# Fused attention, layer norm and routed experts: the expert choice cut in three, stack loads moved, all head copies on ScalarE

## The chip, the cores and the metric

One core of one Trainium2 chip runs the whole program. The metric is the device time of one execution in microseconds (us). TensorE is called PE here, VectorE DVE, ScalarE ACT, GpSimd POOL and SyncE SP, as in the profile. SP computes nothing: it issues transfers.

## The reference

The input is 16 sequences ("batches") of 512 tokens of 128 features, in float32. Each goes through a latent attention with 16 heads, a layer norm, a mixture of 8 experts of which each token takes 2, and a second layer norm.

```
Q = (x @ Wq.T).reshape(b, t, 16, 8);  latent_k = x @ Wk_down.T;  latent_v = x @ Wv_down.T
logits = einsum(einsum(Q, q_to_latent), latent_k) / sqrt(64), masked causally
attn   = softmax(logits);  heads = einsum(attn @ latent_v, v_up)
x = layernorm(x + heads @ Wout.T)
top_logits, sel = top_k(x @ w_gate, 2);  probs = softmax(top_logits)
y = (silu(x @ w1[e]) * (x @ w3[e])) @ w2[e]         for each expert e
x = layernorm(x + sum over the 2 chosen experts of probs * y)
```

## The kernel before, in words

The program has two stages. The first takes the 16 batches through attention and the choice of experts; the second, from 767 us on, runs 144 "jobs", each of which takes 128 rows of one expert through its two layers.

**Steps, quads, units.** The first stage is a loop over steps b (`over_batches`, each engine with its own `step`), written out in full. A step has four quads g of four heads, and a quad has ten units k on PE and ACT; DVE and POOL go by five places m or v for the same ten. I write (g, k) for a unit, and (g, m) for a place, which answers to units 2m and 2m+1. A unit on PE is half a bank of scores for the row maxima (`max_bank`, `mask_bank`, banks `maxs`), and half of the scores themselves (`score_unit`, bank `score`). ACT takes each score half through an exponential into `probs` (L972), DVE reduces each pair of `maxs` halves (`max_unit`, L1195), and POOL clears the future in each pair of `probs` halves (L584). In units 4, 5, 7 and 9 PE also multiplies the probabilities of the quad before with the values (`attend`, L765) into the one bank `attn`. When a quad's heads stand in `attn`, they are copied to `heads_out`, and SP stores them.

There are two `maxs` banks: PE may write the bank of place m only when DVE has reduced place m-2. There is one `attn` bank: the first `attend` of a quad waits for the copy of the quad before.

**Pipeline over steps.** While step b computes the scores of batch b, it projects batch b+2 (`far`): q and k are cut in three bfloat16 parts (`qk_parts`), stored to DRAM by SP (`store_part`), and loaded back as `q_stack` and `k_stack` by ACT's own queue (`load_stack`, L944, two transfers of 384 KB each; it waits for the stores). The maxima of batch b+2's first quad are begun in quad 3 of step b, so at (3, 0) PE waits for both stacks. Step b also finishes batch b-1 (`prev`): SP loads denominators and numerators back (`load_heads`), DVE inverts (`invert_denominators`, L1274), SP stores and loads the reciprocals (`store_recip`), POOL multiplies (`normalize_heads`, L612) and PE projects at (3, 7) (`project_out`, L808). And it chooses the experts of batch b-2 (`done`): PE makes the logits at (1, 5), DVE chooses (`choose_largest`, `choose_index`, `choose_mark`), PE counts ranks (`count_ranks`, L791), DVE places rows and shares (`rank`, `place_rows`, `place_shares`), and POOL scatters 8 groups of rows to DRAM (`scatter`, L627).

**Order.** Nothing schedules at run time. Each engine goes through its list of instructions in the order of the code, and waits on semaphores; the conditions on `(g, k)` and `(g, m)` set the places. An instruction that waits holds back all behind it on its engine.

## Time and profile before

| | us |
|---|---|
| median of three runs | 1074.1 (1072.29 to 1075.88) |
| the profiled execution | 1076.56 |
| its span | 1074.8 |
| first exponential of batch 0, of batch 2, of batch 14 | 74.84, 162.90, 684.17 |
| first matmul of the jobs | 767.04 |
| mean granted clock of PE | 0.911 |

The profile is one execution. Its own time is the span and 1.8 us around it; it is 2.5 us above the median. Of the span, 75 us fill the pipeline, 692 us are the 16 batches, and 308 us are the jobs. Batches 2 to 13 are alike in work and take 521.3 us, 43.4 us each.

### The profile page before, as it was taken

To read this page: it belongs to the slowest core of one execution; us is meant where nothing else is said; L and a number is where in the kernel's file an instruction comes from. 1 tells how busy PE (TensorE), PEld (TensorE's weight loads), DVE (VectorE), ACT (ScalarE), POOL (GpSimd) and SP (SyncE) were. 2 spreads that over 40 slices of the span, in tenths; PEclk is the share of its full clock that TensorE was granted. 3 is DMA by queue.
4 is the path that set the end of the run, shared out by engine and by line. 5 is a ranking of instruction groups with operands and counts; after the bars stand their busy time and mean duration, and the time that the engine had idled before them with its cause. 6 is when DMAs were issued, how large, how long until landed. Compare 5 with 4: busy or idle time off the path is not lost.

```text
span 1074.8 us, 23478 instructions
## 1 busy us (share of the span) xinstructions
PE 885.3 (82%) x7527; PEld 455.5 (42%) x7527; DVE 732.5 (68%) x1788; ACT 614.5 (57%) x1371; POOL 547.2 (51%) x714
## 2 busy tenths in 40 slices
PE   3568888889898888898988988888799999999870
PEld 1233334344343443343443434432366556666540
DVE  2475768887878788868887788765365645557753
ACT  1115657566566575655765666557455545555865
POOL 3103333564646545646465465464365775557642
PEclk9857989999889899988998989888999999999985
DMA  4435259364463554635636445111322332226545
GB/s 111 100 76 128 88 117 263 111 158 128 114 142 123 132 144 118 155 106 125 150 124 137 124 115 142 58 62 57 104 82 67 85 105 83 80 73 185 159 125 156
DMA packets 123446, 126.71 MB, mean 118 GB/s; under 512 B 22940, under 2 KB 103330, under 8 KB 120256
## 3 DMA queue, kind: packets, MB, share of 16 engines
q1 hardware_dynamic: 110528, 83.11, 26.9%
q10 hardware_dynamic: 4096, 25.17, 12.3%
q0 software_dynamic: 8704, 16.93, 4.7%
q8 instruction: 65, 1.06, 0.4%
q14 instruction: 53, 0.43, 0.1%
HBM read 59.66 MB, written 65.75 MB: 117 GB/s over the span
## 4 chain that ended last, share of the span: by engine, by line
PE 50%; DVE 11%; DMA 11%; ACT 9%; POOL 8%; issue 7%; SPq 3%; ACTq 1%; DVEq 0%; POOLq 0%
PE attn L765 10%; PE maxs L888 9%; DVE part_max L1195 7%; PE maxs L713 5%; PE score L906 5%; ACT probs L972 4%; PE score L688 4%; PE misc L830 4%; POOL expert_rows L627 3%; DMA denom<-heads 3%; DMA heads<-heads_out 3%; POOL probs L584 2%; PE maxs L899 2%; PE misc L808 2%; DMA parts_k<-k_parts 2%
## 5 line engine op out<-in xcount | busy, mean ns | idle before, releaser
L972 ACT ACTIVATE probs<-score 128x512 f32<-128x512 f32 x640 | 364.3, 598 | 269.2 <-PE score L688 257.4
L1195 DVE TENSOR_REDUCE part_max<-maxs 128x8 f32<-128x1024 f32 x320 | 386.9, 1219 | 151.4 <-PE maxs L740 148.1
L584 POOL TENSOR_SCALAR_AFFINE_SELECT probs<-probs 128x512 f32<-128x512 f32 (+1 forms) x320 | 175.6, 549 | 337.1 <-ACT probs L972 335.3
L688 PE MATMUL score<-q_stack,k_stack 51*128 51x512 bf16 (+3 forms) x1024 | 255.5, 318 | 28.3 <-ACT probs L972 22.2
L713 PE MATMUL maxs<-k_stack,q_stack 48*128 48x512 bf16 (+3 forms) x1024 | 226.2, 325 | 48.1 <-DVE part_max L1195 33.8
L765 PE MATMUL attn<-probs,v_aug 128*32 128x512 f32 (+3 forms) x2048 | 215.1, 496 | 3.7 <-DVE heads_out L1304 2.1
L653 POOL DMA_INDIRECT expert_results<-q_stack,res_to x144 | 141.8, 985 | 104.6 <-issue 53.1
L713 PEld LDWEIGHTS maxs<-k_stack,q_stack 48*128 48x128 bf16 x1024 | 73.7, 98 | 213.8 <-issue 116.3
L738 PE MATMUL maxs<-ahead,rows_of 64*128 64x256 bf16 (+1 forms) x640 | 159.9, 270 | 0.0
L888 PE MATMUL maxs<-w,k_stack 128*128 x288 | 154.2, 618 | 1.1 <-ACT k_stack L1024 1.0
L627 POOL DMA_INDIRECT expert_rows<-image,row_i x128 | 126.2, 986 | 26.2 <-issue 25.0
L740 PE MATMUL maxs<-ahead,rows_of 64*128 64x128 bf16 (+1 forms) x640 | 131.5, 216 | 0.0
L688 PEld LDWEIGHTS score<-q_stack,k_stack 51*128 51x128 bf16 x1024 | 70.8, 95 | 83.4 <-ACT probs L972 73.5
L1028 ACT ACTIVATE k_stack<-maxs 128x256 f32<-128x256 f32 x144 | 55.2, 383 | 64.0 <-PE maxs L888 63.8
L906 PE MATMUL score<-w2s,k_stack 128*128 x576 | 90.6, 281 | 0.0
L1366 DVE TENSOR_TENSOR k_stack<-k_stack,maxs 128x256 f32<-128x256 f32 x144 | 60.5, 420 | 38.4 <-ACT k_stack L1028 36.9
L906 PEld LDWEIGHTS score<-w2s,k_stack 128*128 128x128 f32 x576 | 77.6, 196 | 1.4 <-issue 1.2
L1034 ACT ACTIVATE q_stack<-score,rows 128x128 f32<-128x128 f32 x144 | 52.8, 368 | 43.0 <-PE score L906 40.4
L899 PEld LDWEIGHTS maxs<-ident,k_stack 128*128 128x128 f32 x288 | 40.8, 144 | 81.8 <-issue 42.5
L740 PEld LDWEIGHTS maxs<-ahead,rows_of 64*128 64x128 bf16 x640 | 63.0, 103 | 25.1 <-issue 7.9
L1363 DVE CAST res_to<-rows 128x1 uint32<-128x1 f32 x144 | 21.8, 151 | 71.6 <-PE maxs L888 67.8
L738 PEld LDWEIGHTS maxs<-ahead,rows_of 64*128 64x128 bf16 x640 | 60.9, 100 | 6.0 <-issue 2.4
(159 smaller groups left out, 1063.8 us busy)
## 6 DMA issues: line engine op xcount, KB each, us to landing
heads<-heads_out SPq DMA_DIRECT2D x64, 256.0 KB
q_stack<-parts_q ACTq DMA_DIRECT2D x32, 384.0 KB, 5.5
k_stack<-parts_k ACTq DMA_DIRECT2D x32, 384.0 KB, 6.6
rows<-expert_rows SPq DMA_DIRECT2D x144, 65.0 KB
probs<-expert_results SPq DMA_DIRECT2D x32, 256.0 KB, 3.5
parts_q<-q_parts SPq DMA_DIRECT2D x16, 384.0 KB, 2.5
parts_k<-k_parts SPq DMA_DIRECT2D x16, 384.0 KB, 2.5
x<-_attn_hidden_states_dram SPq DMA_DIRECT2D x16, 256.0 KB, 3.1
```

The lines of the kernel that those rows point to most:

```text
L584: pool.affine_select(out=blocks, in_=blocks, compare_op=ALU.is_ge, fill=0.0, base=0, pattern=pattern, channel_multiplier=-1).then_inc(s_tr ...
L627: pool.indirect_dma_start(out=xs_dram, out_offset=bass.IndirectOffsetOnAxis(ap=row_i[:, i, j:j + 1], axis=0), in_=image[:, i, j, :], in_of ...
L653: pool.indirect_dma_start(out=y_dram, out_offset=bass.IndirectOffsetOnAxis(ap=res_to[:, u:u + 1], axis=0), in_=res[:, u, :], in_offset=Non ...
L688: return pe.matmul(bank[:, c0:c0 + T - P * j], ks[lo:lo + R, HP * g + pr, P * j:P * j + P], qs[lo:lo + R, HP * g + pr, P * j:T], start=sta ...
L713: pe.matmul(bank[:, c0:c0 + P * (i + 1)], qs[lo:lo + MAX_ROW, HP * g + pr, P * i:P * i + P], ks[lo:lo + MAX_ROW, HP * g + pr, 0:P * (i + 1 ...
L738: pe.matmul(cols, rows_of[lo:lo + HALF, 0], ahead[lo:lo + HALF, 0:n], start=False, stop=True, skip_group_check=True)
L740: last = pe.matmul(cols[:, :, HALF:P], rows_of[lo:lo + HALF, 1], ahead[lo:lo + HALF, 0:n, 0:HALF], start=False, stop=True, skip_group_chec ...
L765: last = pe.matmul(attn[CT * q:CT * (q + 1), P * j:T], v_aug[:, b.buf, v0:v0 + CT], src, start=j == 0, stop=j == TT - 1)
L888: pe.matmul(psH[:, v, :], rowsT[:, n % TR, :], w13[:, bass.ds(expert[n], 1), :].rearrange("p o f -> p (o f)"), start=True, stop=True).then ...
L906: last = pe.matmul(psY[:, v, 0:E], hidT[:, v, c, :], w2_rows[:, :, c, :].rearrange("p o e -> p (o e)"), start=c == 0, stop=c == FC - 1)
L972: act.activation(probs[:, g % 2, k, :], score[:, k % 2], ACT.Exp).then_inc(s_exp, 1)
L1195: dve.tensor_reduce(part_max[:, kind, :, at:at + 4], maxs[:, (g * MB + m) % 2].rearrange("p c (i t) -> p c i t", t=P), AX.X, ALU.max)\
```

## The change

Seven things are moved. No arithmetic is changed.

1. The heads of quads 1 and 3 are copied from `attn` by ACT in unit 1, as those of quads 0 and 2 are; DVE copied them after the maxima of place 0. The last batch's last quad is copied by ACT ahead of a table load.
2. ACT issues the q stack's loads at (1, 7) (was (1, 4)) and the k stack's at (1, 9) (was (2, 0)), beside PE's `attend`.
3. The choice on DVE is cut in three: `choose_largest` stays at (1, 2), `choose_index` moves to (1, 3), `choose_mark` to (1, 4).
4. PE counts ranks at (2, 3) (was (1, 9)); ACT makes the odds at (2, 0) (was (1, 8)).
5. On DVE `rank`, `place_rows` and `place_shares` stand at (2, 1), (2, 2), (2, 3) (were (2, 0), and twice (2, 1)), and `invert_denominators` at (2, 4) (was (2, 2)).
6. POOL's 8 scatters begin at its slot 14 of 20, not 12; the last two fall into the first two slots of the next step.
7. SP stores the first chunk's 8 padding blocks at the end of step 14, not within step 15.

```
@@ sync: step
-                if b.num == B - 1:
-                    sp.wait_ge(s_padi, 1)
-                    for x in range(X):
-                        store_padding(0, x)
                 if b.exists:
                     store_heads(b, 0)
...
+                if b.num == B - 2:
+                    sp.wait_ge(s_padi, 1)
+                    for x in range(X):
+                        store_padding(0, x)
@@ gpsimd: clear_future
-                    place = TRI * g + v - (TRI * QUADS - TT * TOP)
-                    if place >= 0 and done.exists:
-                        scatter(done, place)
+                    slot = TRI * g + v
+                    if slot >= FIRST_SCATTER and done.exists:
+                        scatter(done, slot - FIRST_SCATTER)
+                    if slot < TT * TOP - (TRI * QUADS - FIRST_SCATTER) and late.exists:
+                        scatter(late, TRI * QUADS - FIRST_SCATTER + slot)
@@ tensor: small
-                if (g, k) == (1, 9) and done.exists:
+                if (g, k) == (2, 3) and done.exists:
                     count_ranks(done)
@@ scalar: step
-                        if (g, k) in ((1, 4), (2, 0)) and far.exists:
-                            load_stack(far, g - 1)
-                        if ob.exists and k == 1 and og % 2 == 0:
+                        if (g, k) in ((1, 7), (1, 9)) and far.exists:
+                            load_stack(far, int(k == 9))
+                        if ob.exists and k == 1:
                             act.wait_ge(s_pv, quad(ob, og) + 1)
...
-                        if (g, k) == (1, 8) and done.exists:
+                        if (g, k) == (2, 0) and done.exists:
                             make_odds(done)
...
+            act.wait_ge(s_pv, quad(LAST, QUADS - 1) + 1)
+            act.activation(heads_out[:, QUADS - 1], attn[:], ACT.Copy).then_inc(s_oc, 1)
             act.preload_act_table(ACT.Silu)
@@ vector: step
-                        if ob.exists and m == 0 and og % 2 == 1:
-                            dve.wait_ge(s_pv, quad(ob, og) + 1)
-                            dve.tensor_copy(heads_out[:, og], attn[:]).then_inc(s_oc, 1)
...
                         if (g, m) == (1, 2) and done.exists:
                             choose_largest(done)
+                        if (g, m) == (1, 3) and done.exists:
                             choose_index(done)
+                        if (g, m) == (1, 4) and done.exists:
                             choose_mark(done)
-                        if (g, m) == (2, 0) and done.exists:
+                        if (g, m) == (2, 1) and done.exists:
                             rank(done)
-                        if (g, m) == (2, 1) and done.exists:
+                        if (g, m) == (2, 2) and done.exists:
                             place_rows(done)
+                        if (g, m) == (2, 3) and done.exists:
                             place_shares(done)
-                        if (g, m) == (2, 2) and prev.exists:
+                        if (g, m) == (2, 4) and prev.exists:
                             invert_denominators(prev)
```

On ACT, in quad 1 and the first two units of quad 2 of a step with all its work, the program of before has these rows (the exponentials are `probs<-score`, the two `DMA` rows are the stack loads):

```order
107 L972 ACTIVATE probs<-score 128x512 x3
108 L949 ACTIVATE xT<-misc 128x512
109 L972 ACTIVATE probs<-score 128x512
110 L944 DMA q_stack<-parts_q 48x4096 x2
111 L972 ACTIVATE probs<-score 128x512 x4
112 L954 ACTIVATE odds<-gap 128x4
113 L972 ACTIVATE probs<-score 128x512 x2
114 L944 DMA k_stack<-parts_k 48x4096 x2
115 L972 ACTIVATE probs<-score 128x512
116 L1002 ACTIVATE heads_out<-attn 128x512
```

The changed program has these at the same place:

```order
117 L976 ACTIVATE probs<-score 128x512
118 L1006 ACTIVATE heads_out<-attn 128x512
119 L976 ACTIVATE probs<-score 128x512 x2
120 L953 ACTIVATE xT<-misc 128x512
121 L976 ACTIVATE probs<-score 128x512 x4
122 L948 DMA q_stack<-parts_q 48x4096 x2
123 L976 ACTIVATE probs<-score 128x512 x2
124 L948 DMA k_stack<-parts_k 48x4096 x2
125 L976 ACTIVATE probs<-score 128x512
126 L958 ACTIVATE odds<-gap 128x4
127 L976 ACTIVATE probs<-score 128x512
128 L1006 ACTIVATE heads_out<-attn 128x512
```

A copy of heads now stands after the second exponential of quad 1; the q load stands three exponentials further down, the k load one further up, with only two exponentials between them, and the odds behind both.

On DVE, from the maxima of (1, 3) to the reciprocal, the program of before has the whole choice in one block ahead of row 130, and behind it:

```order
130 L1195 TENSOR_REDUCE part_max<-maxs 128x2x4 x3
131 L1159 TENSOR_TENSOR row_of<-misc,next_row 128x32
132 L1162 TENSOR_TENSOR next_row<-next_row,misc 128x8
133 L1195 TENSOR_REDUCE part_max<-maxs 128x2x4
134 L1168 TENSOR_TENSOR picked<-row_of,chosen_bf 128x4x8 x2
135 L1171 TENSOR_REDUCE row_f<-picked 128x8
...
142 L1195 TENSOR_REDUCE part_max<-maxs 128x2x4
143 L1274 RECIPROCAL rden<-denom 128x64
144 L1195 TENSOR_REDUCE part_max<-maxs 128x2x4 x2
```

The changed program has these from the same place on:

```order
121 L1201 TENSOR_REDUCE part_max<-maxs 128x2x4 x2
122 L1165 TENSOR_TENSOR row_of<-misc,next_row 128x32
123 L1168 TENSOR_TENSOR next_row<-next_row,misc 128x8
124 L1201 TENSOR_REDUCE part_max<-maxs 128x2x4
125 L1174 TENSOR_TENSOR picked<-row_of,chosen_bf 128x4x8 x2
126 L1177 TENSOR_REDUCE row_f<-picked 128x8
127 L1201 TENSOR_REDUCE part_max<-maxs 128x2x4
...
134 L1201 TENSOR_REDUCE part_max<-maxs 128x2x4
135 L1280 RECIPROCAL rden<-denom 128x64
136 L1353 TENSOR_REDUCE row_max<-part_max 128x16
```

The small operations stand between the reductions one at a time, and the reciprocal, which waits for a transfer, has no reduction of this quad behind it any more; the combination of the row maxima is next.

## Rows read from the trace of the kernel before

**Rows 1.** Busy time by stretch: window, length, PE, PEld, DVE, ACT, POOL, PEclk, DMA share, GB/s.

```profile
74.84:118.60 43.76, 36.69 (x324) 15.48 (x322) 26.99 (x30) 25.75 (x49) 13.12 (x22) 0.80 0.36 92
...
421.30:466.23 44.93, 38.76 (x388) 18.18 (x389) 33.98 (x71) 27.14 (x54) 23.11 (x33) 0.89 0.50 128
466.23:509.52 43.29, 37.85 (x392) 17.35 (x390) 35.25 (x73) 27.15 (x53) 23.45 (x34) 0.92 0.50 126
509.52:550.75 41.23, 34.90 (x392) 17.04 (x390) 34.81 (x74) 27.14 (x54) 23.40 (x33) 1.00 0.53 138
```

**Rows 2.** Waits of batches 2 to 13 (total us, times, longest us).

```profile
PE maxs L713 <- DVE part_max L1195: 23.7, 40, 2.1
...
PE misc L791 <- DVE chosen_bf L1149: 8.7, 12, 0.7
PE misc L808 <- POOL headsT L612: 8.0, 7, 1.2
...
DVE rden L1274 <- DMA denom<-heads: 5.4, 5, 1.6
```

**Rows 3.** DVE and PE in batch 8, from (1, 2) to (3, 4).

```profile
437.43 1.22 DVE L1195 TENSOR_REDUCE part_max<-maxs 128x8 f32<-128x1024 f32 x1 [1.38 <-PE maxs L740]
...
449.83 0.55 DVE L1274 RECIPROCAL rden<-denom 128x64 f32<-128x64 f32 x1 [1.11 <-DMA denom<-heads]
...
451.61 0.37 PE L713 MATMUL maxs<-k_stack,q_stack 48*128 48x512 bf16 x1 [1.62 <-DVE part_max L1195]
...
454.52 0.60 PE L713 MATMUL maxs<-k_stack,q_stack 48*128 48x512 bf16 x1 [0.66 <-DVE part_max L1195]
```

**Rows 4.** ACT and its queue (ACTq) in batch 8, (1, 3) to (2, 1).

```profile
435.12 0.31 ACTq L944 DMA_DIRECT2D q_stack<-parts_q  x1
...
438.55 1.08 ACT L972 ACTIVATE probs<-score 128x512 f32<-128x512 f32 x2 [0.60 <-PE score L688]
...
442.60 0.78 ACTq L944 DMA_DIRECT2D k_stack<-parts_k  x2
443.44 0.60 ACT L972 ACTIVATE probs<-score 128x512 f32<-128x512 f32 x1 [0.34 <-issue]
443.93 0.59 ACT L1002 ACTIVATE heads_out<-attn 128x512 f32<-128x512 f32 x1
```

**Rows 5.** DMA issues with us to landing: one at 435.7, one at 53.0.

```profile
parts_k<-k_parts SPq DMA_DIRECT2D x1, 128.0 KB, 6.7
...
parts_k<-k_parts SPq DMA_DIRECT2D x1, 128.0 KB, 1.7
```

**Rows 6.** Step -1: the stack loads' first issue, and PE waiting for the last.

```profile
53.28 0.79 ACTq L944 DMA_DIRECT2D q_stack<-parts_q  x2
...
64.97 0.61 PE L713 MATMUL maxs<-k_stack,q_stack 48*128 48x512 bf16 x2 [0.89 <-DMA k_stack<-parts_k]
```

**Rows 7.** ACT in batches 0 and 1, at (2, 1).

```profile
98.48 0.60 ACT L972 ACTIVATE probs<-score 128x512 f32<-128x512 f32 x1 [2.27 <-DMA parts_k<-k_parts]
...
142.26 0.60 ACT L972 ACTIVATE probs<-score 128x512 f32<-128x512 f32 x1 [3.24 <-issue]
```

**Rows 8.** POOL in batch 10, the multiplication of the heads.

```profile
544.54 1.28 POOL L612 TENSOR_TENSOR headsT<-numer,rden_all 128x512 f32<-128x512 f32 x1
```

**Rows 9.** SP in batch 10 (two rows) and in batch 15.

```profile
537.45 0.33 SPq L413 DMA_DIRECT2D recip<-rden  x1
540.38 0.51 SPq L416 DMA_DIRECT2D rden_all<-recip  x1
...
748.53 8.04 SPq L431 DMA_DIRECT2D expert_rows<-padding  x8
```

**Rows 10.** PE in batches 14 and 15, at (3, 7).

```profile
719.75 1.57 PE L808 MATMUL misc<-woutT,headsT 128*128 128x128 f32 x8 [2.64 <-POOL headsT L612]
...
757.92 0.98 PE L808 MATMUL misc<-woutT,headsT 128*128 128x128 f32 x3 [2.83 <-POOL headsT L612]
```

**Rows 11.** ACT ahead of the jobs.

```profile
763.81 1.28 ACT L1056 ACT_TABLE_LOAD   x1
```

More of the change, by code:

```diff
@@ L526, in _ @@
                 sp.wait_ge(s_o[u], 16 * len(range(u, B, RB)))
+        FIRST_SCATTER = 14
         @block.gpsimd
@@ L565, in step @@
             def step(b):
-                prev, far, done = b.plus(-1), b.plus(2), b.plus(-2)
+                prev, far, done, late = b.plus(-1), b.plus(2), b.plus(-2), b.plus(-3)
                 if isinstance(b.num, int) and 0 < far.num < STACK:
@@ L1393, in shift_of @@
                                          in1=rstd2[:, lo:hi], op0=ALU.mult, op1=ALU.mult).then_inc(s_sh, 1)
-            dve.wait_ge(s_pv, quad(LAST, QUADS - 1) + 1)
-            dve.tensor_copy(heads_out[:, QUADS - 1], attn[:]).then_inc(s_oc, 1)
             for n in range(JOBS + 1):
```

## The prediction

> **What bounds the kernel now.** I read the trace by batch first. [Rows 1] give one batch a row: the window, its length, and PE's granted clock near the end. Batches 8, 9 and 10 issue the same work, yet take 44.93, 43.29 and 41.23 us. The clock tells them apart: 0.89, 0.92 and 1.00 of full speed, that is about 10, 7 and 0 us of the batch at 1.2 GHz and the rest at 2.4. No engine is full: in batch 10 PE is busy 34.9 of 41.2 us and DVE 34.8. The twelve full batches, 2 to 13, take 521.3 us together (684.17 less 162.90), 43.44 each, so batch 10 is what a batch costs when PE's clock stays up.
>
> Then the waits of those batches [rows 2]. PE waits 23.7 us for DVE's maxima, 8.7 us in 12 waits for the chosen experts (0.72 each time), and 8.0 us in 7 waits for the multiplied heads. DVE itself waits 5.4 us in 5 waits for the denominators; everything it has left to do in the quad waits too. [Rows 3] show that in batch 8: DVE stands 1.11 us for the transfer, PE stands 1.62 us at (3, 0) because its bank has not been reduced, and 0.66 us more at (3, 4). This is the last thing that PE does before its clock falls; the same pattern is in the other long batches, 11 and 13. In batch 9 the clock falls at (2, 0) instead, right behind the wait for the chosen experts. So two idle stretches of PE matter twice: by themselves, and by the clock that goes down after them.
>
> From the maxima of place (1, 2) to those of (3, 0), 437.4 to 454.5 in batch 8 [rows 3], DVE has nothing but work and that one wait, 17.1 us less 1.1, so 16 us of work. PE can't pass it by more than two places. So in this stretch DVE sets the end, and moving its small operations about changes when PE waits, not how long the stretch is.
>
> **The change part by part, per batch.**
>
> The *wait for the chosen experts* goes: the ranks are counted at (2, 3), four units later, and the choice is finished about one reduction after where it was. Worth 0.72 us to PE, but PE then meets DVE's pace at (2, 2) and (2, 4), so I count it as nothing in batch 10 and only as a lower chance of the slow clock.
>
> The *denominators* can no longer stop DVE's maxima: 5.4 us over the twelve batches, 0.45 a batch. They also come sooner. They wait for the stores of the heads, which are queued behind the q load: a 128 KB store of k parts, issued at 435.7 just behind it, lands 6.7 us later, where one issued at 53.0 ahead of it took 1.7 [rows 5]. With the q load four microseconds later the stores go first.
>
> The Trainium skill, in "DMA: Bandwidth & Descriptors", on queues, rings and completion order, says that each DMA engine takes turns between the queues that have work, a packet at a time. By an even share the store would need about twice its time alone, 3.4 us; the trace has 6.7, so here the loads go nearly first, and the measured row is what I use.
>
> *ACT's copies* cost 0.59 us each [rows 4], and about 0.5 us of ACT's time when exponentials stand on both sides. In quad 3 ACT's wait for PE covers it (PE waits for DVE at (3, 4) in any case). In quad 1 nothing does: ACT runs without a gap from (0, 9) to (1, 4), and the fifth score of the quad waits for the third exponential. PE loses about 0.4 us there, less than a copy, and hands it to the DVE stretch that follows. DVE's two copies fell where DVE has slack (quad 1, place 0, ahead of its 1.38 us wait for PE, [rows 3]) or behind the reduction that PE waits for (quad 3), so I give it 0.1. If the cover in quad 3 fails, that is 0.4 more. Bounds: a gain of 0.1 to a loss of 0.8 us; I take a loss of 0.3.
>
> *Loads of stacks.* Issuing k at (2, 0) holds up the next exponential by 0.34 us [rows 4]; at (1, 7) and (1, 9) ACT has waits of 0.60 us and more around. Worth up to 0.3, mostly DVE's time; I count 0. But when do they land? Now the q load has its own 7 us and k the next 7. The only place where all four go together is step -1: first issue 53.28, PE released at 64.97, 11.7 us [rows 6]. In batch 8 the new q issue stands at about 439.5 (the second exponential of the row at 438.55, plus 0.4), so the stacks are there at 451.2. PE could be at (3, 0) at about 449.3 (it ended its attend at 450.0 and gains 0.7). So PE waits there for the stacks, up to 1.9 us, nearly as long as it did for DVE. As long as DVE is the bound, this costs only what goes past the end of DVE's own work, 0 to 0.4 us; I take 0.2. What it does to the clock is the open question.
>
> *Reciprocals.* The inversion ends some 2.2 us later relative to the row maxima. From the recip store to the next issue SP takes 1.5 to 2.9 us (2.93 in batch 10, [rows 9]), and the load behind it some 3.3. In batch 10 the inversion would end at 539.65, so the reciprocals land between 544.5 and 545.9; the multiplication starts at 544.54 now [rows 8], held by POOL's scatters. Two scatters fewer (about 1 us each) stand ahead of it, but it can't use that. So the 8.0 us stay, and may grow by up to 1 us a batch; I take 0.1.
>
> The *odds* (0.2 us on ACT) and the two late scatters (in POOL's quad 0, where it is busy less than half) are hidden by those engines' waits; without that cover, 0.2 us.
>
> *Clock.* Batch 9 is 2.1 us longer than batch 10 and batch 8 is 3.7, of which about 1.1 is the denominators. So one fall of the clock costs 2 to 2.6 us, and every full batch but one has one. The fall at (2, 0) should be rare, since its wait is gone and the counting falls where PE is ahead; the one at (3, 3) may stay through the late stacks. I take half the batches with one fall, at 2.6: 1.3 a batch.
>
> Sum for a full batch: 41.2 (batch 10) + 0.3 + 0.2 + 0.1 + 1.3 = 43.1, against 43.44: 0.3 saved, 12 times, 4 us.
>
> *Batches 0 and 1.* ACT stood 2.27 us at (2, 1) until the k parts had landed, and 3.24 us in batch 1, where its queue stood at the same place [rows 7]. The clock is at 0.80 in batch 0 [rows 1]. Now the store lands before the q load is issued, and the wait at (1, 9) finds it done. 5.5 us of waits less about 1.5 for later stacks, and a microsecond of clock: 5 us.
>
> *Batches 14 and 15.* No loads. At (3, 7) PE waits 2.64 and 2.83 us for the multiplied heads [rows 10], which POOL reaches after five scatters, now three. 2 us and 1 us back, and 1 us of clock in batch 14, since the choice's wait goes: 4 us in all.
>
> *Padding.* SP spends 8.04 us on it in batch 15 [rows 9], ahead of the stores of heads and of the first loads of jobs. These come 5 us sooner, but PE starts the jobs at 767.04 after the last heads' copy, and rows are there by then. Worth 0.
>
> *The start of the jobs.* ACT now copies the last heads and only then loads its table, 1.28 us [rows 11], which lay in a wait. The first rows' copies follow behind: +0.6 us. The Trainium skill, in "ScalarE: Activation LUTs", on what the table load costs, adds a drain of 1.38 us behind it, which would make this term 2.0; the rows show ACT at work again without one being visible, so the sum keeps 0.6.
>
> Total: 4 + 5 + 4 - 0.6 = 12.4 us off the profiled 1076.6, hence 1064.2; the median of the three runs lies 2.5 below the profiled one, so **1062 us**.
>
> **The rivals.**
>
> *The clock stays up (all steps as wished).* The stacks land by 450.5 because two pairs overlap better than in step -1, and PE's waits are spread too thin to bring the clock down. Then a full batch takes 41.8, 1.6 less than now: 19 + 9 - 0.6 = 28 us, 1046. For it: the biggest single waits go. Against it: the loads' total time is the same.
>
> *The stacks come late and the clock falls each time (slower).* The q load is issued 4 us later, so the stacks come about 1.6 us later than now while PE is there 0.7 us sooner. If PE stands more than some 1.6 us at (3, 0), as in batch 8 today, the clock falls in every batch at (3, 3): 41.8 + 2.6 = 44.4, 1.0 more than now in each of twelve; and if DVE's reduction of (3, 0) is also held 0.4 us, 44.8. That is 16 us lost against 8.4 won: 1082. At 44.1 a batch it comes out even. Numerators and denominators, now in the same stretch as the q load, speak for it.
>
> The Trainium skill's page "TensorE: Matmul & The Clock Gate", in its part on the clock gate, says that PE idle for long goes to 1.2 GHz until it has been busy again; by that it is the length of one idle stretch that counts, which speaks against this change if one stretch of 1.9 us stays. The trace agrees that the fall follows such a stretch [rows 3].
>
> *DVE is the bound and nothing moves in a full batch.* The falls of the clock only change place: 43.4 again. Then only the edges win: 8.4 us, 1066.
>
> *The copies on ACT cost 0.8.* ACT is not covered in quad 3 either: 5 us on top of the forecast, 1067.
>
> **How the numbers follow.** The forecast (about half the batches without a fall) gets 0.42, and 1062; its own range is 1055 to 1069. The clock staying up 0.23 (1040 to 1052). Nothing moves, or dear copies, 0.18 (1063 to 1071). Late stacks 0.17 (1072 to 1085). A measurement of this kernel tells from no change about 0.3%, 3.2 us. Slower, above 1077.3: 0.11 out of the last case. Same, 1070.9 to 1077.3: 0.11, from the last case's lower part and the edges of the third. Faster: 0.78. The range that leaves out 2 in 10 runs from 1042 to 1075.
>
> **What would show it right or wrong.** No wait of PE for the chosen experts and none of DVE for the denominators; ACT's wait in batches 0 and 1 gone. A wait of PE for the k stack at (3, 0) of 1 to 2 us in most batches (absent: first rival; over 2: second). The granted clock of full batches by row, 1.00 in about half. The 128 KB store landing in about 2 us, and the q load in 7 or more. Quad 1 longer by 0.4 us, from 10.0 us. The wait for the multiplied heads about as it was in full batches, and shorter in 14 and 15. I would be wrong by most if PE's clock answers to something other than these stretches, since 1.3 us a batch, 16 in all, hang on it.

## The result, and the profile after

The changed kernel takes 1093.5 us (median of four runs, 1093.16 to 1100.74) against 1073.6 of the kernel before in the same session (1072.29 to 1075.88). The ratio is 1.0199, 95% interval 1.0153 to 1.0245: it is slower, where the forecast was 1062 and faster. The profiled execution took 1093.3 us, its span is 1091.6, 16.8 more than before.

The batches of the changed kernel, by the view of [rows 1] (batches 0, 8, 9, 10, then 14 and 15):

```profile
75.84:118.46 42.62, 37.03 (x324) 15.37 (x322) 26.34 (x29) 26.03 (x49) 13.10 (x22) 0.80 0.38 94
...
425.91:470.20 44.29, 37.69 (x392) 17.26 (x390) 33.11 (x71) 27.81 (x56) 23.33 (x33) 0.92 0.50 131
470.20:514.12 43.92, 37.82 (x392) 17.36 (x390) 33.19 (x71) 27.80 (x55) 23.30 (x33) 0.92 0.49 129
514.12:559.53 45.41, 40.36 (x392) 18.27 (x390) 32.89 (x71) 27.81 (x55) 23.31 (x33) 0.85 0.49 128
691.46:733.71 42.25, 35.52 (x335) 14.22 (x332) 27.84 (x72) 25.11 (x49) 21.24 (x32) 0.84 0.18 57
733.71:776.21 42.50, 39.57 (x226) 11.34 (x226) 12.98 (x58) 24.03 (x47) 20.58 (x31) 0.60 0.25 73
```

DVE does less than in [rows 1] (33 us a batch, 34 to 35 before), and batch 10, which ran with its clock up before, is the longest now, at 0.85. The 16.8 us lie like this: 1.0 ahead of the first exponential (75.84), 1.0 won back in batches 0 and 1, 7.3 in the twelve full batches (691.46 less 162.88 is 528.6, 44.05 each), 6.6 in batches 14 and 15 (776.21 less 691.46 is 84.75; before, 78.12), and 2.8 from the last exponential on. Against the forecast, which had 12.4 us less, that is 29 us: 11.3 in the full batches, 10.6 in batches 14 and 15, 4.0 in batches 0 and 1, and some 3 at the two ends.

The waits of batches 2 to 13, against [rows 2]:

```profile
PE maxs L717 <- DMA k_stack<-parts_k: 30.7, 11, 3.6
...
PE maxs L717 <- DVE part_max L1201: 10.5, 15, 1.5
...
PE misc L795 <- DVE chosen_bf L1155: 3.0, 10, 0.5
```

The waits that were to go went: the chosen experts from 8.7 to 3.0 us, DVE's from 23.7 to 10.5, and the rows for the denominators and the multiplied heads are gone. In their place stands one wait for the k stack, 2.8 us each time, in eleven of the twelve batches. Batch 8, PE at (3, 0), then the clock ahead of that wait, behind it, and after (columns as in [rows 1]):

```profile
457.53 0.39 PE L717 MATMUL maxs<-k_stack,q_stack 48*128 48x512 bf16 x1 [3.31 <-DMA k_stack<-parts_k]
```

```profile
425.91:454.22 28.31, 25.44 (x288) 11.93 (x285) 22.75 (x51) 21.23 (x43) 13.75 (x21) 1.00 0.59 149
457.53:464.50 6.97, 6.92 (x45) 2.25 (x45) 3.27 (x3) 3.90 (x8) 4.59 (x6) 0.54 0.42 139
464.50:470.20 5.70, 5.33 (x63) 3.08 (x60) 4.12 (x8) 2.29 (x5) 3.36 (x5) 0.96 0.23 63
```

PE stood 3.31 us with its clock at 1.00, and the 7 us behind that ran at 0.54, which is the 1.2 GHz level but for an edge. Such a low stretch stands in every full batch. By the granted clock of every batch, a stretch at the low level began, before, between 21 and 26 us of a batch in six of the twelve, from 30 us on in five, and batch 10 had none. In the changed kernel one begins from 30 us on in all twelve, and between 21 and 26 us in two of them as well. DVE was held as well: its reduction of (3, 0) came at 458.30 after 1.02 us idle:

```profile
458.30 1.23 DVE L1201 TENSOR_REDUCE part_max<-maxs 128x8 f32<-128x1024 f32 x1 [1.02 <-PE maxs L744]
```

The transfers of that batch (size of each, median us to landing) against [rows 5]: the 128 KB store lands in 2.8 us, not 6.7, but the loads take longer.

```profile
q_stack<-parts_q ACTq DMA_DIRECT2D x2, 384.0 KB, 7.3
k_stack<-parts_k ACTq DMA_DIRECT2D x2, 384.0 KB, 11.0
...
parts_k<-k_parts SPq DMA_DIRECT2D x1, 128.0 KB, 2.8
```

### The profile page after: what moved, and what is told of

It reads as the page before. It is cut to its first block, busy times and chain, and to the rows that moved or that the text cites. A ratio compares the mean times of both kernels' runs of the same rounds, so it can differ in the third digit from the quotient of the medians.

```text
span 1091.6 us, 23478 instructions
## 1 busy us (share of the span) xinstructions
PE 904.8 (83%) x7527; PEld 455.5 (42%) x7527; DVE 703.5 (64%) x1756; ACT 624.8 (57%) x1403; POOL 545.4 (50%) x714
## 4 chain that ended last, share of the span: by engine, by line
PE 54%; DMA 16%; ACT 10%; DVE 9%; issue 6%; SPq 3%; POOL 1%; ACTq 1%; POOLq 0%; DVEq 0%
PE attn L769 13%; DMA k_stack<-parts_k 12%; PE maxs L892 9%; PE maxs L717 6%; DVE part_max L1201 6%; PE score L692 5%; PE score L910 5%; ACT probs L976 4%; PE misc L834 4%; PE maxs L903 2%; PE misc L812 2%; PE maxs L742 2%; PE misc L787 1%; PE misc L838 1%; PE attn L886 1%
## 5 line engine op out<-in xcount | busy, mean ns | idle before, releaser
L692 PE MATMUL score<-q_stack,k_stack 51*128 51x512 bf16 (+3 forms) x1024 | 262.9, 327 | 21.8 <-ACT probs L976 15.0
L769 PE MATMUL attn<-probs,v_aug 128*32 128x512 f32 (+3 forms) x2048 | 226.2, 519 | 1.5 <-POOL probs L586 1.5
L744 PE MATMUL maxs<-ahead,rows_of 64*128 64x128 bf16 (+1 forms) x640 | 133.7, 219 | 0.0
L1038 ACT ACTIVATE q_stack<-score,rows 128x128 f32<-128x128 f32 x144 | 52.8, 367 | 43.4 <-PE score L910 40.9
L744 PEld LDWEIGHTS maxs<-ahead,rows_of 64*128 64x128 bf16 x640 | 64.0, 105 | 27.0 <-issue 11.7
L903 PEld LDWEIGHTS maxs<-ident,k_stack 128*128 128x128 f32 x288 | 40.7, 144 | 82.7 <-issue 42.7
```

What stands on the lines that cost most here:

```text
L692: return pe.matmul(bank[:, c0:c0 + T - P * j], ks[lo:lo + R, HP * g + pr, P * j:P * j + P], qs[lo:lo + R, HP * g + pr, P * j:T], start=sta ...
L744: last = pe.matmul(cols[:, :, HALF:P], rows_of[lo:lo + HALF, 1], ahead[lo:lo + HALF, 0:n, 0:HALF], start=False, stop=True, skip_group_chec ...
L769: last = pe.matmul(attn[CT * q:CT * (q + 1), P * j:T], v_aug[:, b.buf, v0:v0 + CT], src, start=j == 0, stop=j == TT - 1)
```

## The experiments

Each ratio is to the kernel before on the same chip, from up to 23 runs of it. Single runs spread by 1% and more (before took 1066 to 1093 us over these sessions), so ratios and intervals count, not single times. A table at the end of this section has the clock of each run.

**One part at a time.** First the parts, the first run taking one out of the changed kernel, the others adding one to the kernel before.

```
e1  changed:  if (g, k) in ((1, 4), (2, 0)) and far.exists: load_stack(far, g - 1)
e2  before + if (g, k) in ((1, 7), (1, 9)) and far.exists: load_stack(far, int(k == 9))
e3  before + if ob.exists and k == 1: ... act.activation(heads_out[:, og], attn[:], ACT.Copy)
e4  before + points 3 to 6 of the change (choice, ranks, rows, shares, inversion, odds, scatters)
```

e1, loads back: 

> The changed kernel with only the stack loads put back: q at (1, 4), k at (2, 0). If the late stacks are what the full batches lost by (PE stands 2.55 us a batch for the k stack, and the clock falls behind it), the wait of PE for the k stack at (3, 0) is gone from all batches but the first, a full batch takes 43.0 to 43.4 us instead of 44.05, and the time is 1093.5 less 8 to 13, so 1080 to 1085; the rest of the loss, in batches 14 and 15 and at the jobs, stays. If the copies on ScalarE or the moved choice are the cause, the time stays within 3 us of the changed kernel's 1093.5.

Measured 1.0173 (1.0133 to 1.0214): not told apart from the change. The wait for the k stack is gone, but its full batches take 44.4 us, not 43.0 to 43.4.

e2, loads alone: 

> The kernel of before with only the stack loads moved to (1, 7) and (1, 9). Late stacks as the cause: PE waits 2 to 2.6 us for the k stack at (3, 0) in nearly every batch, the clock falls behind it, and the time is 1073.6 plus 6 to 14, so 1080 to 1088. If the loads are harmless alone (VectorE hides them in the stretch that it bounds), 1070 to 1077.

Measured 0.9996 (0.9965 to 1.0026), though PE waits 24.9 us for the k stack in 11 waits, as foreseen.

e3, copies alone: 

> The kernel of before with only the copies of the heads of quads 1 and 3, and the last one, moved from VectorE to ScalarE. By my forecast's term a full batch loses 0.3 us and the start of the jobs 0.6, some 4 us: 1076 to 1079. If the copies are what made the changed kernel slow: 1085 or more. If VectorE's stretch is shortened more than ScalarE's is lengthened: 1068 to 1073.

Measured 1.0064 (1.0026 to 1.0101), 6.9 us.

e4, choice alone: 

> The kernel of before with only the choice in three pieces, the ranks, rows, shares, inversion, odds and scatters moved as in the change. Late stacks or copies as the cause: the waits for the chosen experts go, those of VectorE for the denominators too, and the time is 1073.6 less 3 to 10, so 1063 to 1070. If the moved choice is itself harmful (reciprocals later, heads multiplied later, batches 14 and 15 longer): 1077 or more.

Measured 1.0209 (1.0165 to 1.0253). So the theory with which I went in, the late stacks, fell: they cost nothing alone and the changed kernel is as slow without them. The part that I had counted as a small gain makes as large a loss by itself as the whole change. The waits of PE in e4's full batches:

```profile
PE maxs L717 <- DVE part_max L1199: 37.9, 36, 1.5
...
PE misc L795 <- DVE chosen_bf L1153: 2.7, 12, 0.2
```

The wait for the chosen experts is gone, and the one for DVE's maxima grew from 23.7 to 37.9: PE runs ahead in quad 1 and stands for the same DVE later. In e1, batch 10, this is all in one place, (3, 2) and (3, 4), 1.47 and 1.03 us within two; and behind it the clock:

```profile
546.17 0.33 PE L717 MATMUL maxs<-k_stack,q_stack 48*128 48x384 bf16 x1 [1.47 <-DVE part_max L1201]
548.32 0.60 PE L717 MATMUL maxs<-k_stack,q_stack 48*128 48x512 bf16 x1 [1.03 <-DVE part_max L1201]
```

```profile
515.68:548.32 32.64, 27.23 (x309) 12.88 (x307) 26.88 (x63) 24.51 (x48) 17.27 (x26) 0.99 0.54 132
548.32:559.86 11.54, 11.54 (x83) 5.11 (x84) 6.01 (x9) 3.64 (x8) 6.00 (x8) 0.60 0.38 120
```

This pair of waits, and the low clock behind it from some 32 us of the batch on, stands in all twelve full batches of e1. Up to the end of the second wait, at 32.64 us, batch 10 is 0.6 us behind batch 10 of before, which was there at 32.03:

```profile
541.55 0.39 PE L713 MATMUL maxs<-k_stack,q_stack 48*128 48x512 bf16 x1 [0.66 <-DVE part_max L1195]
```

Then PE is busy without a gap, at 0.60, and 2.3 us more are lost there (44.17 us in all against 41.23).

**Which piece of the choice.**

```
e5   e4, with   if (g, m) == (2, 2) and prev.exists: invert_denominators(prev)
e7   before + points 1, 2, 6, 7 of the change and the odds; choice whole, as before
e9   before +   if (g, m) == (2, 4) and prev.exists: invert_denominators(prev)
e10  before + choose_largest, _index, _mark at (1, 2), (1, 3), (1, 4); count_ranks at (2, 0)
e11  changed, with invert_denominators at (2, 2)
e12  e10 + points 2, 6, 7 of the change and the odds
```

e5: 

> The moved choice alone (the run before it of that kind took 1101.8), with the inversion of the denominators put back to (2, 2). Theory: the small operations now stand last ahead of quad 3, PE meets VectorE there with two waits of 1.4 and 1.0 us at (3, 2) and (3, 4), and its clock falls behind them in every batch. Then 0.54 us less ahead of the row maxima shortens these waits a little, and the time falls by 0 to 8 us, to 1094 to 1102; the clock still falls at (3, 3) in most batches. If the inversion's place is the whole cause: 1072 to 1080. Rival, that the moved choice costs by its own waits and not by the clock: within 3 us of 1101.8.

Measured 1.0113 (1.0057 to 1.0170), about 1% less than e4: more than the theory's 8 us at most, and far from the inversion as the whole cause.

e7: 

> The changed kernel with the choice put back whole on VectorE and PE (choose at (1, 2), ranks at (1, 9), rows and shares at (2, 0) and (2, 1), inversion at (2, 2)); loads, copies, odds, scatters and padding are moved as in the change. If the moved choice is the loss, what is left is that of the loads and the copies apart, 0 and 6 us: 1076 to 1083. If two parts of the change only lose together: 1088 or more.

Measured 0.9983 (0.9947 to 1.0018): the rest of the change together is neutral, and 0.9983 times 1.0209 is 1.0192, near the 1.0199. (The odds and the scatters are moved in both runs.) That the copies cost 0.64% alone in e3 and nothing here is not explained.

e9: 

> The kernel of before with one line changed: the inversion of the denominators at (2, 4) instead of (2, 2). Putting it back took the ratio of the moved choice from 1.0209 to 1.0113, so it is half the loss there. If that half is the inversion's own (it stands directly ahead of the row maxima and of the reduction of (3, 0) that PE waits for, and the heads are multiplied 2 to 4 us later): slower than before by 4 to 12 us, with PE's waits for VectorE at (3, 2) and (3, 4) longer by 0.5 us each and the low clock above before's 6.3 us a batch. If it only costs where the rest of the choice stands in the same place: within 3 us.

Measured 1.0004 (0.9960 to 1.0048): harmless alone.

e11: 

> The changed kernel with the inversion put back to (2, 2). The denominators land at 21 to 26 us of a batch there and (2, 2) is reached at 26 to 27, so VectorE does not stand. The same step was worth 1% with the moved choice alone: 1.008 to 1.013 against before, where the changed kernel has 1.020. If its place is of no account once PE waits for the late k stack anyway: 1.017 to 1.022.

Measured 1.0128 (1.0072 to 1.0183). Between e11 and the change that is 0.7%, between e5 and e4 1%. The first lies at the edge of the two intervals; both point the same way, and e9 does not: the inversion's place seems to cost only behind the moved rows and shares. One thing goes with it. POOL, which multiplies the heads, waits 21 us for the reciprocals in the full batches of e1 and e4, 12 times, and not at all in before, e5 and e11 (1.5 us in e9).

e10: 

> The kernel of before with the choice on VectorE in three pieces, at (1, 2), (1, 3) and (1, 4), and the ranks counted at (2, 0) instead of (1, 9). Rank, rows, shares, inversion, odds and scatters stay where they were. If the loss comes with the rows and shares at (2, 2) and (2, 3), the split itself gains: quad 1 takes about 8.5 us instead of 10.0, quads 2 and 3 give 1 to 1.5 of it back, and the time is within 6 us below before, 0.994 to 1.000. If it comes with the split (PE gets 1.5 us ahead in quad 1 and stands for VectorE in one place later, where the clock falls): ratio 1.005 to 1.012.

Measured 1.0296 (1.0239 to 1.0353), for a reason that neither expectation had: at (2, 0) PE comes before the marks are made. One batch of it, PE and then the clock ahead of and behind the wait:

```profile
542.46 0.19 PE L791 MATMUL misc<-chosen_bf,before 128*128 128x32 bf16 x1 [2.50 <-DVE chosen_bf L1149]
```

```profile
520.73:542.30 21.57, 17.65 (x188) 8.49 (x185) 17.54 (x41) 15.29 (x31) 9.71 (x15) 1.00 0.52 150
542.30:549.20 6.90, 6.74 (x56) 2.38 (x60) 4.24 (x14) 3.40 (x7) 1.07 (x3) 0.57 0.81 157
```

The same picture as at (3, 0) above, in another quad and for another releaser. That wait stands in all twelve batches, 30.0 us in sum, so e10 doesn't tell what the split alone does.

e12: 

> The parts of the change that have not lost, together: the choice in three pieces with the ranks at (2, 0), the loads at (1, 7) and (1, 9), the odds at (2, 0), the scatters from slot 14, the padding in step 14; copies on VectorE, rank, rows, shares and inversion as before. If waits that are spread leave the clock up as often as before: 0.990 to 1.000. If the gain in quad 1 lets PE stand longer for the late k stack (2 us more than the 2.2 us it stands with the loads alone) and its clock falls behind that: 1.004 to 1.012.

Measured 1.0129 (1.0074 to 1.0184); it has e10's wait (28.6 us in 12), so its two theories aren't told apart. Why it is 1.7% quicker than e10 with that wait is open.

**Is it the clock?** These runs add matmuls that nobody reads where PE stands; e14 and e16 also put the inversion back.

```
+ def keep_busy(b, g, n):
...
+     for _ in range(n):
+         pe.matmul(misc[:, P:T], k_stack[b.buf][0:MAX_ROW + PARTS, HP * g, 0:P],
+                   q_stack[b.buf][0:MAX_ROW + PARTS, HP * g, P:T], start=True, stop=True, skip_group_check=True)
e6   e4:       8 ahead of max_bank at (3, 2), 3 ahead of the transposition at (3, 4)
e8   before:   4 ahead of count_ranks at (1, 9), 3 at (3, 0), 3 at (3, 4)
e13  e1:       8 at (3, 2), 3 at (3, 4)          e14  e13 with 5 at (3, 2), inversion at (2, 2)
e15  changed:  14 at (3, 0)                      e18  changed:  7 at (3, 0)
e16  changed:  14 at (3, 0), 3 at (2, 2), inversion at (2, 2)
e17  e2:       12 at (3, 0)
```

e15: 

> The changed kernel, late loads and all, and in a full batch PE does 14 matmuls of 384 columns that nobody reads ahead of the maxima of (3, 0), where it waits 2.55 us for the k stack. Theory of the clock: the falls behind this wait go, a full batch takes 42.0 to 43.0 us instead of 44.05, and the ratio is 0.985 to 1.005. If they come at another place or the wait itself is the loss: 1.015 to 1.025.

Measured 0.9955 (0.9919 to 0.9991). Work was added, and 2.4% went: the changed kernel now beats the one before. A batch of it with no slow clock at all:

```profile
337.06:378.78 41.72, 37.05 (x405) 17.95 (x404) 33.20 (x70) 27.79 (x55) 23.11 (x33) 1.00 0.51 141
```

e18: 

> The changed kernel with 7 matmuls instead of 14 in the wait at (3, 0), so that about 1.3 us of the 2.55 stay. If the length of the one stretch in which PE stands decides: about as good as 14, 0.994 to 1.004. If it is the work done around it: half way, 1.004 to 1.012. If it has no effect at all: 1.015 to 1.025.

Measured 1.0133 (1.0082 to 1.0183). With half the matmuls 8 waits for the k stack are left, 11.3 us in sum, up to 2.3; the gain is 0.7% out of 2.4, at the edge of the intervals and between the second and third case. Half the filling brought much less than half the gain.

e17: 

> The kernel of before with the stack loads at (1, 7) and (1, 9) (ratio 0.9996 by itself, PE waits 2.2 us for the k stack at (3, 0), clock low 6.8 us a batch), and 12 matmuls that nobody reads ahead of that wait. If the late loads lose by the clock alone: clock low 2 to 4 us a batch, ratio 0.982 to 0.993. If the clock falls in this kernel because of the waits of quads 1 and 2: 0.996 to 1.003.

Measured 0.9951 (0.9920 to 0.9981), 1072.2 us against 1078.3: with e15 the quickest here. Against e2 the low clock falls from 6.9 to 2.6 us a batch. The gain in time, 0.45% by the ratios, is at the edge of the noise. It would mean that the late loads had gained something which the clock behind their wait hid; the kernel of before with 12 such matmuls at (3, 0) was not run, so that is not shown. One more thing is in this trace:

```profile
PE misc L791 <- DVE chosen_bf L1165: 8.8, 12, 0.7
```

The wait for the chosen experts is there in all twelve batches, as before, and eight of them have no slow clock at all.

e16: 

> The best version that the runs point to: the changed kernel with 14 matmuls that nobody reads at (3, 0) (ratio 0.9955 by itself, full batch 43.0, clock low 3.1 us a batch), the inversion back at (2, 2), and 3 more such matmuls at (2, 2), where PE stands 0.6 us and the clock still falls in some batches. If the remaining falls at (2, 4) and (2, 9) go: full batch 41.8 to 42.5, ratio 0.978 to 0.990. If the two edits are of no account: 0.992 to 0.999.

Measured 0.9987 (0.9951 to 1.0024): no better than e15, so no gain of the two edits is to be seen.

e6: 

> The moved choice alone, and in a full batch PE does matmuls that nobody reads where it would stand: 8 of 384 columns ahead of the maxima of (3, 2), 3 ahead of the transposition of (3, 4). They add work and take nothing away; VectorE's work is the same. If the slow clock behind the two waits is the loss, the granted clock stays up in quad 3, quad 3 takes 12 to 13 us instead of 14.4, and the time is 1101.8 less 12 to 30: 1072 to 1090. If the waits for VectorE are the loss themselves, the time stays at 1101.8 or gets longer by up to 10.

Measured 1.0142 (1.0091 to 1.0194), down from 1.0209, at the edge of the noise.

e13: 

> The changed kernel with the stack loads put back (that alone: ratio 1.0173, the clock low for 10.2 us of quad 3 in nearly every batch, right behind PE's waits of 1.6 and 1.0 us for VectorE at (3, 2) and (3, 4)), and in a full batch PE does matmuls that nobody reads in these two waits: 8 of 384 columns ahead of the maxima of (3, 2), 3 ahead of the transposition of (3, 4). If the clock behind the two waits is the loss, it stays up in quad 3, a full batch takes 41.3 to 42.3 us, and the ratio to before is 0.975 to 0.993. If the clock falls elsewhere instead, as it did when the moved choice alone was filled: 1.005 to 1.015. If the wait and not the clock costs: 1.015 to 1.025.

Measured 1.0180 (1.0131 to 1.0228), and e14: 

> As the run before it, with the inversion at (2, 2) too and only 5 of the matmuls ahead of (3, 2). Theory of the clock: the same as the run before it within 0.5%, since less is filled but less is waited. If the inversion's place matters by itself: faster than it by 0.5 to 1%.

Measured 1.0074 (1.0044 to 1.0105). Filling the waits for DVE brings back a third at most in e6 and nothing in e13. The waits of e13's full batches show where it went:

```profile
POOL headsT L616 <- DMA rden_all<-recip: 26.6, 12, 3.6
...
PE misc L812 <- POOL headsT L616: 13.9, 6, 3.4
```

PE no longer stands long at (3, 2) and (3, 4) (0.8 us at most), but in six batches it then stands 1.7 to 3.4 us at (3, 7) for the multiplied heads, where e1 has no such wait. e6 has 10.9 us of it in nine. The clock moved with it: in e1 it is low from 32 us on in every batch; in e13 it falls between 22 and 26 us in nine batches and from 34 us on in eleven. So the second case came true in its mechanism, falls at another place, though not in its size; and behind the wait for DVE lay a second one, for reciprocals that come late. In e14, with the inversion back, the wait for the heads is gone; that speaks for the inversion as its gain over e13, but the smaller filling is not ruled out.

e8: 

> The kernel of before, and in a full batch PE does matmuls that nobody reads: 4 of 384 columns ahead of the ranks at (1, 9), 3 at (3, 0), 3 ahead of the transposition at (3, 4). If it is the falls of the clock that make a full batch 43.4 us rather than 41.2, and these waits bring them about, 5 to 25 us are gained: 1052 to 1072. If the clock answers to something else, the extra work costs 0 to 8 us: 1077 to 1085.

Measured 0.9990 (0.9954 to 1.0026): no gain, and no cost either, the lower end of the second case. The wait for the chosen experts shrank from 8.7 to 2.7 us, and the clock still fell between 21 and 26 us in four batches.

The twelve full batches of each profiled execution, by the view of [rows 1] (from the first exponential of batch 2 to that of batch 14); the last column is twice (1 less the clock) by the length, in twelfths, and good to 0.4 us, since the clock is rounded:

| kernel | ratio | length, us | PEclk | us at 1.2 GHz a batch |
|---|---|---|---|---|
| before | 1 | 521.3 | 0.93 | 6.1 |
| changed | 1.0199 | 528.6 | 0.91 | 7.9 |
| e1 loads back | 1.0173 | 533.3 | 0.88 | 10.7 |
| e2 loads alone | 0.9996 | 520.2 | 0.92 | 6.9 |
| e3 copies alone | 1.0064 | 521.6 | 0.94 | 5.2 |
| e4 choice alone | 1.0209 | 537.7 | 0.90 | 9.0 |
| e5 e4, inversion back | 1.0113 | 531.6 | 0.90 | 8.9 |
| e6 e4, filled | 1.0142 | 532.7 | 0.93 | 6.2 |
| e7 all but choice | 0.9983 | 520.7 | 0.93 | 6.1 |
| e8 before, filled | 0.9990 | 521.4 | 0.94 | 5.2 |
| e9 inversion alone | 1.0004 | 522.0 | 0.92 | 7.0 |
| e10 ranks at (2, 0) | 1.0296 | 540.5 | 0.90 | 9.0 |
| e11 changed, inversion back | 1.0128 | 531.2 | 0.89 | 9.7 |
| e12 e10, loads, padding | 1.0129 | 535.1 | 0.89 | 9.8 |
| e13 e1, filled | 1.0180 | 547.5 | 0.90 | 9.1 |
| e14 e13, inversion back | 1.0074 | 529.3 | 0.92 | 7.1 |
| e15 changed, filled | 0.9955 | 516.0 | 0.96 | 3.4 |
| e16 e15, inversion back | 0.9987 | 522.6 | 0.95 | 4.4 |
| e17 loads, filled | 0.9951 | 510.7 | 0.97 | 2.6 |
| e18 changed, half filled | 1.0133 | 528.5 | 0.93 | 6.2 |

A profiled execution is one of several: that of e17 is 8.5 us below its kernel's median, that of e13 9.5 above, the others are within 6.3.

The clock sorts them roughly: the two shortest have the highest clock, and those at 0.90 or less are among the longest. It does not explain all. e6 has the clock of before and takes 11.4 us more, e13 takes 26 more at 0.90, and e4 4.4 more than e1 with less slow clock. e10 pays for its wait as well, and e6 and e13 have those for the heads; for e4 it is open.

What does a microsecond at 1.2 GHz cost? From e1 to e17 a batch loses 8.1 us of slow clock and 1.88 us of time; within before alone, batches 9 and 10 differ by 6.9 and 2.1 [rows 1]. So I estimate a quarter to a third of one here; the first pair differs in its order of work too. The Trainium skill, in "TensorE: Matmul & The Clock Gate", among its terms, puts the penalty at half of the throttled time; these rows are below that, probably since part of PE's slower work falls into waits that it would have had.

## Why the prediction was wrong, point by point

**Chosen experts, and the clock: the step that failed.** The forecast counted the end of this wait as nothing by itself and as a lower chance of the slow clock, and took 1.3 us of clock a batch, half the batches without a fall. Measured: the moved choice alone is 1.0209, no full batch of the changed kernel is without a fall, and its clock is low for 7.9 us a batch, not the 4 or 5 that half the batches with one fall of 7 to 10 us would give. At a quarter to a third of that, the term is 2.0 to 2.6 us and not 1.3. A full batch took 44.05 us, not 43.1.

Two things were wrong in it. First, I had read the falls at (2, 0) as the work of the wait for the chosen experts. That wait was in all twelve batches and the fall in half of them, batch 10 had the one without the other, e8 shortened the wait and the falls stayed, and e17 has the wait in every batch and the best clock of all. In the changed kernel these falls went from six to two, but in e4, also without the wait, there are eight. Second, I had written that PE can't pass DVE and that moving DVE's small operations "changes when PE waits, not how long the stretch is". DVE's work from (1, 2) to (3, 0) did stay (15.5 us a batch before, 15.2 in the changed kernel, in e1 and in e4), and I didn't carry it on: idle time that stays, taken out of (1, 9) and (2, 0), is found again in one or two places at quad 3, and there it is followed by a fall in all twelve batches, not in five.

That the clock is the way of the loss is shown for the wait at (3, 0) by e15: work was added, and 2.4% of time went. e17 says the same more faintly. For the waits at (3, 2) and (3, 4), which are what the moved choice makes with the loads in their old place, it is likely but not shown: e1 loses its time behind them, at the low clock, and filling them in e13 did take the falls away there, but others came at other places, together with the wait for the multiplied heads. So what the moved choice would cost with its clock up stays open, as does what the split does without the rest, since my one run of it (e10) made a wait of its own.

**Late stacks.** Predicted at 451.2 in batch 8, 11.7 us behind the first issue, and a wait of up to 1.9 us, which costs 0.2. Measured: 13.4 us behind the first issue at 444.09, a wait of 3.31 us, DVE held 1.02 us. The mechanism was right, its size was not. Numerators (256 KB, 7.0 us to landing) are now under way in the same stretch, which step -1 of [rows 6] did not have; that they are the reason was not tested. Alone it is not the loss (e2: 0.9996), but with the moved choice its wait is where the clock falls, and filling it brings all back (e15). The rival on late stacks was nearly right for the full batches: it had a wait of more than some 1.6 us, a fall in every batch and 44.4 us, measured 2.8 us, a fall in every batch and 44.05. Its 1082 was too low since it took over the 8.4 us of gains at both ends, which did not come.

**Denominators.** Right: that wait is gone, and the store behind it lands in 2.8 us where 2 were forecast.

**Copies on ACT.** A loss of 0.3 us a batch and 0.6 at the jobs, 4 us. e3 measured 6.9 us (2.8 to 10.9); quad 1 of its full batches takes 10.50 us, 10.04 before. Right in size, within the interval; but the full batches of its profile take 521.6 us in all, 521.3 before, at a better clock, so where the loss lies is not shown. In the changed kernel quad 1 is not longer by 0.4 us but shorter, 9.39 us: the end of the wait for the chosen experts outweighs the copy there, and quads 2 and 3 give it back.

**Reciprocals.** Forecast: PE's wait for the multiplied heads stays at 8.0 us or grows. It left the full batches, as PE comes to (3, 7) later. The reciprocals did come later, as the 21 us of POOL's waits in e1 and e4 show, and e13 shows what that costs once PE isn't late. The inversion's place alone costs nothing (e9).

**Batches 0 and 1.** 5 us forecast, 1.0 measured (88.06 to 87.04). ACT's waits of [rows 7] for the k parts are gone, and in batch 0 it stands for PE instead, whose clock is 0.80 as before:

```profile
102.89 0.60 ACT L976 ACTIVATE probs<-score 128x512 f32<-128x512 f32 x1 [1.81 <-PE score L692]
105.03 1.33 ACT L976 ACTIVATE probs<-score 128x512 f32<-128x512 f32 x2 [1.54 <-PE score L692]
```

The wait was real, but PE was the bound behind it. The 1.0 us itself is within what these two batches differ by from run to run, 83.6 to 89.9 us.

**Batches 14 and 15.** 4 us of gain forecast, 6.6 of loss measured. The wait for the multiplied heads did shrink, from 5.5 us in two to 1.2 in one [rows 10], but the clock fell from 0.87 to 0.72. Over all runs these two batches take 73.6 us (clock 0.88, e5) to 84.75 (0.72), and 80.8 and 82.7 in e3 and e7, which have no moved choice. So the size goes with the clock, each figure is of one execution, and no part of the change could be named for it. This is 10.6 us of the distance between forecast and result, nearly as much as the full batches, and it stays open.

**Padding and start of the jobs.** 0 and +0.6 forecast. The first matmul of the jobs stands 4.6 us behind the last exponential's start, 4.75 before: ACT's table load lies behind the copy and costs nothing. The table load, against [rows 11]:

```profile
780.61 1.28 ACT L1062 ACT_TABLE_LOAD   x1
781.90 0.28 ACT L1028 ACTIVATE k_stack<-attn 128x128 f32<-128x128 f32 x1
```

ACT is at work again 0.01 us later, so the drain that the Trainium skill, in "ScalarE: Activation LUTs", on what the table load costs, puts behind it does not show here either. The jobs took 3.0 us more (310.8, 307.8 before), but 306.1 to 312.6 over the other runs, whose job code is that of one of the two: no effect of the change is to be seen. Nor is one in the first exponential, 1.0 us later here: over all runs it stands at 74.1 to 76.5.

## What to carry to other kernels

A small wait of an engine that another one bounds is not idle time to be won: taken away, it may come back later, and perhaps in one piece. Before such a wait is removed, ask where the engine will stand next and for how long in one place. Where its clock falls behind a long stand, cheap work put into that place (14 matmuls here, 2.4 us of PE a batch) can be worth more than the order of everything around it; but look first for what the engine waits for next, since in e13 that took the gain away. A wait that stands in every batch can't be the whole reason for a fall that is in half of them: compare the batches that have the one without the other. And test the parts of a change apart before believing the most visible new wait: here it was in the chain of waits with 12% of the span and cost nothing alone.

## What was not expected of the hardware

- Right behind a stand of PE of 2.50 us (e10) or 3.31 us (changed) the clock was 0.57 and 0.54 over the next 7 us; behind 1.47 and 1.03 us with 1.1 us of work between, 0.60 over 11.5 us (e1).
- Matmuls whose result nobody reads can keep the clock up: 14 of 384 columns a batch at (3, 0), low clock 7.9 to 3.4 us a batch and ratio 1.0199 to 0.9955; 7 of them, 6.2 us and 1.0133. At (3, 2) and (3, 4) the falls moved to other places and the time did not fall (e13).
- Two pairs of loads, 1.5 MB, took 13.4 us from the first issue to PE's release in batch 8, with 256 KB of numerators under way too, and 11.7 in step -1 without them.
